# A mixture-of-experts, attention, mixture-of-experts kernel: the last batch routed by halves inside attention's last steps, the first unit's product ahead of the second's transposes, and the routing stage's statistics shared out

## The diff under test

In the routing stage, the means and variances of four of the eight tiles of chunks 2 to 7 are computed by ScalarE instead of VectorE, the input has two buffers, the reciprocal is taken for the two chosen experts alone, slot and tile are derived in fewer steps, and the loop over chunks is written out. The first expert stage loads the attention weights and the first batch's input towards its end. Both expert stages start with the first unit's first product ahead of the second unit's transposes, and the second one loads four groups ahead of the next weights. Attention's first batch is normalized and projected by halves, and its weights are split ahead of the sums of gathered rows. Batch 6 is routed earlier within batch 7's steps, and batch 7 is routed as two halves of 512 tokens, the first in the last steps and the second behind them.

```diff
+    def preload_attention(self, sp):
+        for h in range(2):
+            sp.dma_start(self.xa[:, h * HALF:(h + 1) * HALF, :], self.x[h * HALF * P:(h + 1) * HALF * P, :].rearrange(
+                "(j p) d -> p j d", p=P)).then_inc(self.xa_in[h], 16)
+        sp.dma_start(self.raw_w[:], self.wqkvT.rearrange("(c p) e -> p c e", p=P)).then_inc(self.at_w_in, 16)
...
+    def act_means(self, act, c):
+        act.wait_ge(self.x_in[c % 2][0], c // 2 * 16 + 16)
+        for j in range(HALF):
+            last = act.activation(self.unused[:, j, :], self.xc[c % 2][:, j, :], ACT.Identity, scale=1.0 / D,
+                                  accum_out=self.mv[:, j, 0:1])
+        last.then_inc(self.means, 1)
+    def pool_mean16(self, pool, c):
+        pool.wait_ge(self.means, c + 1 - WHOLE)
+        stand_alone(pool, self.s)
+        pool.tensor_scalar(self.mean16[:], self.mv[:, 0:HALF, 0], 1.0 / 16.0, None, ALU.mult).then_inc(self.mean16_ok, 1)
+    def act_squares(self, act, c):
+        act.wait_ge(self.mean16_ok, c + 1 - WHOLE)
+        for j in range(HALF):
+            last = act.activation(self.unused[:, j, :], self.xc[c % 2][:, j, :], ACT.Square, bias=self.mean16[:, j:j + 1],
+                                  scale=-1.0 / 16.0, accum_out=self.mv[:, j, 1:2])
+        last.then_inc(self.squares, 1)
...
+    def dve_stats(self, dve, c):
+        after(dve, self.meanvar, c)
+        tiles = range(0 if c < WHOLE else HALF, TPC)
...
-        link(dve.tensor_scalar(self.ex1[:], self.ex[:], 1.0, None, ALU.add))
-        link(dve.reciprocal(self.prob[:], self.ex1[:]))
+        link(dve.tensor_scalar(self.ex1[:], self.ex[:], -1.0, -1.0, ALU.mult, ALU.add))
         stand_alone(dve, s)
-        for j in range(TPC):
-            last = dve.max(self.top[:, j, :], self.prob[:, j * E:(j + 1) * E])
+        for j in range(self.n):
...
+class HalfRouter(Router):
+    n = HALF
...
+        tiles = slice(h * HALF, (h + 1) * HALF)
+        self.xc = [r.xc[0][:, tiles, :]] * 2
+        self.xn = r.xn[(CHUNKS - 1) % 2][:, tiles, :]
+        self.xnT = r.xnT[:, :, h * HALF * P:(h + 1) * HALF * P]
+        self.small_buffers(sb)
+        self.to_slot = sb("to_slot", [P, TOPK * HALF], U32)
...
-        def chunks(eng, step):
-            step(0)
-            with eng.Fori(1, end - 1) as c:
+            return c + n <= end
+        def chunks(step):
+            for c in range(CHUNKS):
                 step(c)
...
             def _(act):
                 def step(c):
+                    if there(c, 2):
+                        r.act_means(act, c + 2)
                     if there(c, 1):
-                        r.act_turn(act, c + 1)
+                        r.act_turn(act, c + 1, [0, 1])
+                        if there(c, 2):
+                            r.act_squares(act, c + 2)
+                        r.act_turn(act, c + 1, [2, 3])
                         r.act_exp(act, c + 1)
                     if there(c, 2):
                         r.act_norm(act, c + 2)
                 r.act_norm_turn(act, 0)
+                r.act_norm(act, 1)
                 r.act_exp(act, 0)
-                r.act_norm(act, 1)
-                chunks(act, step)
+                chunks(step)
...
-                        if j % GPE == 2 and first:
-                            clear(i * 2 + j // GPE)
+                        if j in (1, 3) and first:
+                            clear(i * 2 + j // 2)
+                        if first and i is end and j == GPE:
+                            s.preload_attention(sp)
...
-                    for j in range(2):
+                    for j in range(4):
                         take(0, j)
                     load(1, 1)
-                    for j in range(2, AHEAD):
+                    for j in range(4, AHEAD):
...
                 turn_unit(0, 0)
+                mm_up(0, 0)
                 turn_unit(0, 1)
-                mm_up(0, 0)
...
                 x_high_unit(0, 0)
+                gelu(0, 0)
                 x_high_unit(0, 1)
-                gelu(0, 0)
...
-                for part in range(4):
+                for part in range(2):
                     split_w(0, 0, part)
                 x_low_unit(0, 0)
+                for part in range(2, 4):
+                    split_w(0, 0, part)
+                split_h(0, 0)
                 x_low_unit(0, 1)
...
+                def scale_half(h):
+                    pool.wait_ge(meanvar, norm_parts(0, h))
+                    norm_factors(pool, s, mv, vareps, rstd, shift, scaled, h * NORM_STEPS, HALVES[h])
...
+                def last_body(b):
+                    r.pool_scale(pool, b - 1)
+                    for k in range(TOPK):
+                        r.pool_send(pool, b - 2, k)
+                    r.pool_gates(pool, b - 1)
+                    r.pool_send(pool, b - 1, 0)
+                    last_half[0].pool_scale(pool, b)
+                    r.pool_send(pool, b - 1, 1)
+                    last_half[1].pool_scale(pool, b + 1)
+                    for h in range(2):
+                        last_half[h].pool_gates(pool, b + h)
+                        for k in range(TOPK):
+                            last_half[h].pool_send(pool, b + h, k)
...
-                scale(0)
+                scale_half(0)
+                scale_half(1)
...
+                def last_steps(b):
+                    first_half, second_half = last_half
+                    for i in range(TPC):
+                        turn_p(b, i)
+                        if i in (1, 2):
+                            r.pe_turn(pe, b - 1, [2 * i - 2])
+                        if i == 3:
+                            r.pe_logits(pe, b - 1)
+                        if i == TPC - 1:
+                            first_half.pe_turn(pe, b, [0])
+                        if i + 2 < TPC:
+                            scores(b, i + 2)
+                        if i == 4:
                             r.pe_rank(pe, b - 1)
-                    if b is not end:
-                        qk(b + 1, range(0, 4))
-                        if routed(b):
-                            r.pe_rank(pe, b - 1)
-                        qk(b + 1, range(4, PROJ_QK))
+                        if i > 0:
+                            mix(b, i - 1)
+                        if i in (1, 2):
+                            r.pe_turn(pe, b - 1, [2 * i - 1])
+                        if i == TPC - 1:
+                            first_half.pe_turn(pe, b, [1])
+                    first_half.pe_logits(pe, b, [0, 1])
                     mix(b, TPC - 1)
-                turn_x(0)
+                    first_half.pe_rank(pe, b)
+                    for u in range(2):
+                        second_half.pe_turn(pe, b + 1, [u])
+                    for u in range(2):
+                        second_half.pe_logits(pe, b + 1, [u])
+                    second_half.pe_rank(pe, b + 1)
+                    second_half.pe_count(pe)
...
+                turn_x(0, [0, 1])
                 pe.wait_ge(w_ok, 3)
-                qk(0)
+                qk(0, [0, 1])
+                turn_x(0, [2, 3])
+                qk(0, range(2, PROJ_QK))
                 pe.wait_ge(bv_ok, 4)
                 bodies(pe, body)
-                r.pe_gate_start(pe, end)
-                r.pe_gate_end(pe, end)
-                r.pe_rank(pe, end)
-                r.pe_count(pe)
...
+                def last_steps(b):
+                    first_half, second_half = last_half
+                    for i in range(TPC):
+                        high_p(b, i)
+                        if i == 0:
+                            r.act_norm(act, b - 1, range(0, 4))
+                        if i in (1, 2):
+                            r.act_turn(act, b - 1, [2 * i - 2])
+                        if i == 3:
+                            r.act_exp(act, b - 1)
+                        if i + 2 < TPC:
+                            exp(b, i + 2)
+                        if i in (1, 2):
+                            r.act_turn(act, b - 1, [2 * i - 1])
+                        if i == 1:
+                            r.act_norm(act, b - 1, range(4, 8))
+                        if i == 6:
+                            first_half.act_norm(act, b)
+                    first_half.act_turn(act, b, [0, 1])
+                    first_half.act_exp(act, b)
+                    second_half.act_norm(act, b + 1)
+                    second_half.act_turn(act, b + 1, [0, 1])
+                    second_half.act_exp(act, b + 1)
...
+                def last_route_stats(b, i):
+                    h, j = i // HALF, i % HALF
+                    part = last_half[h]
+                    dve.wait_ge(summed, b * TPC + i + 1)
+                    last = dve.bn_stats(part.stats[:, j, :], x2[:, i, :])
+                    if j == HALF - 1:
+                        last.then_inc(part.stat, 1)
+                        part.dve_mean_var(dve, b + h)
...
-                        if routed(b) and i == (7 if b < end else 6):
```

(95 more changed lines are left out.)

277 lines of the change are left out of this document (166 added, 111 removed).

## The program it belongs to

```python
x = x + 0.5 * ffn(layernorm(x)); x = x + attn(layernorm(x)); x = x + 0.5 * ffn(layernorm(x))
...
# ffn: 16 experts, 2 per token, capacity = int(1.25 * 8192 * 2 / 16) = 1280 rows each
probs = sigmoid(xf @ gate_w.T)
top_vals, sel = top_k(probs, 2)
weights = top_vals / (top_vals.sum(-1, keepdims=True) + 1e-06)
ranks = take_along_axis(cumsum(one_hot(sel.reshape(-1), 16)), sel) - 1   # place in the expert's queue
h = gelu(einsum('ecd,edf->ecf', padded, w1)); out = einsum('ecf,efd->ecd', h, w2)
out = (gathered * weights).reshape(T, 2, d).sum(axis=1)
# attn: qkv = x @ W_qkv.T + b; softmax(q k^T / 16, causal) v, one head of 256
```

## Where the time went without the edit

| what | value |
| --- | --- |
| time, median of 3 (lowest, highest) | 1637.99 us (1637.61, 1639.74) |
| the profiled execution, and its span | 1639.06 us, 1637.3 us |
| PE, DVE, ACT, POOL busy | 1442.5, 1092.3, 689.7, 805.8 us |
| DVE and PE busy from 80 to 100 us | 18.89, 18.46 us |
| PE busy from 600 to 620, to 640, to 660 us | 7.89, 0.00, 14.39 us |
| PE busy from 1120 to 1130, to 1140, to 1150, to 1160 us | 8.34, 4.01, 6.86, 0.97 us |
| PE busy from 1160 to 1180, to 1190, to 1200 us | 0.00, 0.66, 6.06 us |

### Profiler output for the unedited kernel

One profiled execution on the slowest core, in us unless ns is written; L12 is line 12 of the kernel. 1 busy time (PEld: TensorE's weight loads), 2 busy tenths in 40 slices (PEclk: granted clock), 3 DMA queues, 4 the chain that ended last, 5 costly groups with the idle time before them and its releaser, 6 DMA issues. The chain is left out here.

```text
span 1637.3 us, 29003 instructions
## 1 busy us (share of the span) xinstructions
PE 1442.5 (88%) x9500; PEld 1295.6 (79%) x9501; DVE 1092.3 (67%) x2834; ACT 689.7 (42%) x1348; POOL 805.8 (49%) x793
## 2 busy tenths in 40 slices
PE   4897699999999982899999999998089999999995
PEld 4675499999999871788888888887079989999995
DVE  4998566667667744768777777764166665777762
ACT  3431244344344431355554554553044444454442
POOL 1533643334344306234557557553525655777664
PEclk9999999999999995999999999998589999999998
DMA  4441375657566536234434434421257676777753
GB/s 136 158 141 38 101 229 160 213 150 240 164 212 202 190 131 190 81 121 121 136 129 161 138 129 160 136 91 70 90 158 154 130 152 113 165 143 161 162 96 46
DMA packets 186171, 233.25 MB, mean 142 GB/s; under 512 B 15329, under 2 KB 164321, under 8 KB 186081
## 3 DMA queue, kind: packets, MB, share of 16 engines
q1 hardware_dynamic: 143072, 154.44, 29.8%
q0 software_dynamic: 43008, 77.63, 21.4%
HBM read 121.00 MB, written 111.02 MB: 142 GB/s over the span
## 5 line engine op out<-in xcount | busy, mean ns | idle before, releaser
L920 POOL DMA_INDIRECT out<-m_yo,m_xg x160 | 269.9, 1687 | 181.6 <-ACT m_yo L1116 109.4
L1054 PE MATMUL psum<-m_w2h,m_hh 128*128 128x256 f32 x1092 | 310.7, 284 | 0.0
L1054 PE MATMUL psum<-m_w2h,m_hl 128*128 128x256 f32 x1092 | 309.0, 283 | 0.0
L1054 PE MATMUL psum<-m_w2l,m_hh 128*128 128x256 f32 x1092 | 308.9, 283 | 0.0
L910 POOL DMA_INDIRECT m_xg<-rows,m_gidx x160 | 164.6, 1029 | 223.8 <-ACT m_yo L1111 182.6
L1103 ACT ACTIVATE m_h<-psum 128x512 f32<-128x512 f32 x320 | 189.8, 602 | 186.3 <-PE psum L1026 185.9
L1136 DVE TENSOR_TENSOR m_xl<-psum,m_xh 128x512 fp32r<-128x512 f32 x160 | 104.9, 687 | 202.4 <-ACT m_xh L1092 201.7
L1150 DVE TENSOR_TENSOR m_hl<-m_h,m_hh 128x512 fp32r<-128x512 f32 x320 | 222.4, 695 | 11.0
L1054 PEld LDWEIGHTS psum<-m_w2l,m_hh 128*128 128x128 f32 x1092 | 209.3, 192 | 1.7
L1054 PEld LDWEIGHTS psum<-m_w2h,m_hh 128*128 128x128 f32 x1092 | 209.2, 192 | 1.7
L1054 PEld LDWEIGHTS psum<-m_w2h,m_hl 128*128 128x128 f32 x1092 | 209.3, 192 | 0.0
(11 more groups left out here) (216 smaller groups left out, 3030.0 us busy)
## 6 DMA issues: line engine op xcount, KB each, us to landing
rows<-m_empty SPq DMA_DIRECT2D x16, 1440.0 KB, 6.1
m_xg<-rows SPq DMA_DIRECT2D x80, 288.0 KB, 3.3
y<-m_yo SPq DMA_DIRECT2D x80, 256.0 KB, 2.3
raw<-w SPq DMA_DIRECT2D x32, 512.0 KB, 5.4
m_raw<-w SPq DMA_DIRECT2D x32, 512.0 KB, 5.4
r_xc<-x SPq DMA_DIRECT2D x16, 512.0 KB, 4.4
rows<-r_xn SPq DMA_DIRECT2D x8, 1024.0 KB, 7.1
at_xa<-x SPq DMA_DIRECT2D x16, 512.0 KB, 4.9
```

The lines of the kernel that those rows point to most:

```text
L920: pool.indirect_dma_start(stream[:, :], bass.IndirectOffsetOnAxis(xg[j % NXG][:, t, TOKEN:TOKEN + 1].bitcast(U32), axis=0), yo[b][:, t, :] ...
L1054: last = pe.matmul(out, a[p][:, f, at + t * P:at + (t + 1) * P], b[w][:, f, :], start=(n == 0), stop=(n == 3 * FC - 1))
```

## Expected

TensorE was taken to bound the expert and attention stages, so gains come from routing and TensorE's gaps between stages: 12 + 4.8 + 4.5 + 5.5 + 12 = 39 us, so 1638 becomes 1599 us, range 1587 to 1611.

## Timing with the edit

The kernel now needs 1.4% less time.

The changed kernel takes 1615.3 us (median of 4, 1611.32 to 1618.52) against 1638.78 us before (median of 4): a ratio of 0.9856, 95% interval 0.9829 to 0.9883, so 23.5 us faster. The forecast was 1599 us, with a range that ended at 1611. The profiled execution took 1613.14 us, 2.2 us less than the median, so the two profiled spans lie further apart (26.1 us) than the medians.

What follows compares the result with a forecast made beforehand.

Steps and rivals of the forecast that it cites:

- Routing: Routing stage: a chunk can't take less than some 15.5 us, against 17.4; 2 us for six chunks, 12 us.
- the loop's terms: Routing chunk: 8.8 us from placing to next transposes, 6.2 of transposes and logits, about 1 for the rank; some 15.5 us.
- Starts of the expert stages: Both expert stages: first product, no longer behind the second unit's transposes, starts earlier, saving 4.8 and 4.5 us.
- Attention's start: Start of attention: first half's scaling begins some 7 us earlier, later transposes give part back; 5.5 us saved.
- Attention's end: Attention's last steps: sixteen scatters move into the last batch's steps, despite waits of 4 to 7 us; 12 us saved.

## Review

### Why the prediction was right in its sign and wrong in its size

**The main cause of the gain is the routing stage.** It ended 14.9 us earlier (165.6 to 150.6 us), of 26.1 us between the profiled spans; attention's start gave 6.3, attention's end 4.7, and the starts of the two expert stages 0.4 together. The median moved by 23.5 us where 39 were forecast, and 1615.3 us lay above the range of 1587 to 1611.

**Routing, forecast 12, measured 14.9: mechanism right, size near, partly by luck.** The step was that VectorE's relief of some 3 us a chunk would not all be earned, because TensorE's transposes and logits, then the rank, the placing and the one-hots make a loop of 15.5 us. Chunks took 15.2 to 15.6 us against 17.4, and VectorE waited 0.8 us for the rank in one. But the loop's terms as given (8.8, 6.2 and about 1 us) add up to 16.0, not 15.5, which would have made the term 8 us instead of 12; the first of them, from the placing to the next transposes, took 8.2 us in the changed kernel. From the first placing to the last the chunks saved 11.0 us. The forecast left out the start: the first placing came at 36.4 instead of 40.3 us, as VectorE waited 4.8 us for input instead of 22.1. With all statistics on VectorE again and the rest kept, the first placing still came at 36.7 us, a chunk took 16.3 to 16.7 us, VectorE waited for the rank only in the last two chunks, and routing ended 5.4 us later; so the statistics moved to ScalarE carry about a third of the routing's gain. The other 9.5 us belong to the second input buffer, the shorter chain and the written-out loop together; they weren't taken apart.

**Starts of the expert stages, forecast 4.8 and 4.5, measured -0.2 and 0.6: this step failed.** It priced the first product's earlier start and took it for the stage's. Behind the first transposes the first product did start 5.0 and 4.4 us sooner than before. But the transposes for the second unit, which had been done while data was awaited, now came behind it, and VectorE made their low parts after four splits of the first unit's result. So 3.7 us went by from the last pair of matmuls of the first unit's product to the second unit's, in both stages: in the second one 1.0 us of transposes, and two waits of 1.69 and 0.34 us for VectorE. With the old order put back in both stages, all else as changed, that distance was 0.5 us: 3.2 us lost a stage. Then came the clock. It fell behind the first stage's pause, to 0.50 (1.2 GHz) from 177 to 180 us, and with the slower rise at the start that stage's first product took 4.3 us more than at 2.4 GHz throughout, where it had taken 2.0 more before; in the second stage it was 1.8 against 1.2. That adds up: 5.0 - 3.2 - 2.3 is a loss of 0.5 us, and 4.4 - 3.2 - 0.6 a gain of 0.6, from the first transposes to the second product (22.9 to 23.4 and 19.9 to 19.3 us). The kernel with the old order took 1611.4 us against 1615.6 for the changed one beside it, so the reordering costs 4.2 us. In the profiled executions the order by itself loses 0.7 us (1.3 us gained in the first stage, 2.0 lost in the second); the clock's part was 2.9 us in the first profiled execution of the changed kernel and 5.6 in a second one.

In the second stage two parts of the change work against each other. With the old order, loading four groups ahead of the next weights instead of two is worth 3.8 us (16.6 us from first transposes to first second-product, 20.3 us without it), and the prediction didn't name it. With these loads the old order starts its first product after 4.6 us instead of 7.8, so the new order starts it only 1.2 us sooner (3.4 us), loses 3.2 us behind it, and gives back 2.0 us of what the loads earn.

**Attention's start, forecast 5.5, measured 6.3: right.** The first projection came 7.1 us sooner behind the experts' end, where some 7 had been forecast, and 0.8 us of that was given back up to the value products. With the first batch normalized and projected whole again, the value products came 5.0 us later behind the experts' end, and the kernel took 1619.2 us against 1615.3. So the halves carry it; the other 1.3 us, which the early loads and splits of the weights may carry, weren't tried.

**Attention's end, forecast 12, measured 4.7: right mechanism, wait and its reach mis-sized.** The forecast expected ScalarE and TensorE to wait 4 to 7 us for the first half's scale factors behind GpSimd's scatters. They waited 8.7 and 7.7 us, and the second half's mean came 16 us later against the start on batch 6's factors than the whole batch's did before (61.1 against 45.0 us). Of these 16 us, 4.6 lie ahead of the wait: the last step's exponentials began 36.1 us after that start instead of 31.5, in steps in which batch 6's routing now stands earlier. The wait also cost clock: it read 0.50 from 1114 to 1119 us, and the 21 products behind the wait took 4.6 us. With the factors computed after 3 scatters instead of 8, ScalarE waited 2.4 us, the clock stayed at 1.00 and the products took 2.6 us, the mean came 8.6 us earlier, the last scatter 4.4 us earlier and the kernel took 1612.5 us against 1615.6. That wait is shorter than the forecast's own 4 to 7 us, so the mis-sized wait accounts for at most 4.4 of the missing 7.3 us. The other 2.9 us are GpSimd's queue, by the rows of that kernel: from batch 6's first scatter, 34.8 us after the start on its factors, to the last one at 81.7 us it waits nowhere over 0.8 us for another operation, with 32 scatters of 1.27 us and 6 us of factors and gates between them. No run shortened that queue, so this share is read from a trace and not shown by an experiment.

A scatter's bar in these timelines, 0.96 us, isn't the transfer. The Trainium skill, "Perfetto Trace Analysis", section "DMA Instruction — SWDGE (GPSIMD)", says the profiler's end is when the last DSP has generated the descriptors, not when the data has moved. The trace agrees: the last scatter was issued at 1151.89 us, with a bar that ends at 1152.85, while the next stage's first load, which waits until all scatters have landed, was issued at 1160.75.

**The sum.** The terms added up to 38.8 us, and 26.1 were measured between the profiled spans. 9.3 expected and 0.4 found at the experts' starts, and 12 expected and 4.7 found at attention's end, are 16.2 us too much; routing and attention's start gave 2.9 and 0.8 us more than forecast, and the stretches that the forecast took as unchanged lost 0.2: 38.8 - 16.2 + 3.7 - 0.2 = 26.1.

### What to carry to other kernels

Price a reordering at the first instruction that needs all of the work moved, not at the one that is moved ahead. Here the first product started 4.5 us sooner than in the old order in the one stage and 1.2 us in the other, and the next one lost 3.2 us behind it in both. Look also at what a new pause does to TensorE's clock: where it fell behind the pause, 12 pairs of products took 1.7 us longer, and the 21 products behind the wait in attention 2.0 us. When a short job is put into an engine's queue among long ones, look for who waits for it: four small operations behind eight scatters of 1.27 us held ScalarE for 8.7 us. Where one engine is relieved, compute the loop through the others first: it told that a chunk would shorten by some 2 us and not by the 3 us taken off VectorE.

### What the runs showed of the hardware that wasn't expected

The granted clock in the records and the speed of the instructions disagreed in routing. The windows view of both kernels (us, TensorE busy with its count, granted clock, DMA share, GB/s), of before:

```profile
90.00:100.00 10.00, 8.82 (x43) 1.00 0.07 12
```

and of after:

```profile
84.00:100.00 16.00, 14.58 (x83) 0.55 0.44 133
```

Before, the records show full clock there, 2.4 GHz, and after a little over half. Yet the same four float32 transposes took 1.06 us in both (in the timelines at 90.37 us before and 94.98 after), and 0.60 us in attention in both (1035.24 before, 1028.17 after), with a granted clock of 1.00 there. By their duration TensorE ran at 1.2 GHz through nearly all of both routings (in the changed one, four of its groups of four transposes took 0.81 to 1.01 us). So the record of the kernel before is the wrong one, and the fall of the routing's clock digits on the page from 9 to 5 cost nothing. The Trainium skill, "TensorE: Matmul & The Clock Gate", section "Seeing it yourself", warns that clock events in traces have been seen to be unreliable on trn2; these rows agree.

The executions of the changed kernel spread from 1611 to 1618 us, and its profiled ones differ in TensorE's clock in the expert stages' first products. The windows view, the same columns, of the second stage in the first profiled execution:

```profile
1175.68:1178.68 3.00, 1.47 (x7) 1.00 0.37 124
1178.68:1181.68 3.00, 3.00 (x15) 1.00 0.00 0
```

and of the one profiled when the changed kernel ran again:

```profile
1175.99:1178.99 3.00, 1.04 (x9) 1.00 0.34 111
1178.99:1181.99 3.00, 2.93 (x9) 0.73 0.00 0
1181.99:1184.99 3.00, 3.00 (x11) 0.70 0.00 0
```

What TensorE did just before was the same in both: eight transposes of 1.04 us and the two waits for VectorE, 3.70 us from pair to pair. Further back they differ: the first unit's pairs had run at 1.2 GHz for longer in the second execution (1167.38 to 1173.52 us, against 1167.07 to 1170.46). In the one case the second unit's product then ran at 2.4 GHz, in the other partly at 1.2 GHz, its matmuls at 1.05 us a pair instead of 0.62, and the stretch to the second product took 19.3 and 22.3 us. With the old order, without these waits, the clock read 1.00 through the same product. Over both stages, the first products of five profiled executions with the new order took 3.2 to 8.7 us more than at 2.4 GHz throughout (6.0, 8.7, 8.2, 5.1 and 3.2), and those of three with the old one, the kernel before among them, 2.4 to 3.2 us. Behind the pause the clock fell in 6 of the 10 starts with the new order, by the durations of the pairs, and in none of the 6 with the old. What decides between the two outcomes stays open, and the executions that weren't profiled show nothing of it.
